# Tanh of the cell into the recurrence's own PSUM columns, the output gate apart from step 96, and work moved around the root of y

### What does this kernel compute?

```python
# ada: modulated linear layer
d = rsqrt(einsum('bi,io->bo', ys * ys, weight * weight) + EPS)
out = einsum('bsi,io->bso', x * ys[:, None, :], weight) * d[:, None, :]
# attention, causal, 16 heads of 8, 4 key heads, ternary weights, rms norms, rotary
y = softmax(mask(q @ k.T * scale)) @ v
x = x + ternary_linear(rms_norm(y), w_proj)
# LSTM over the sequence, one step per position
def step(carry, xw_t):
    prev_h, prev_c = carry
    a = xw_t + prev_h @ Wh
    i, f, o = sigmoid(a[:, :H]), sigmoid(a[:, H:2*H]), sigmoid(a[:, 2*H:3*H])
    g = tanh(a[:, 3*H:])
    next_c = f * prev_c + i * g
    next_h = o * tanh(next_c)
    return (next_h, next_c), next_h
# FFN with fake quantisation of activations and weights (maximum over the whole tensor)
x = x + down(quant(silu(gate(quant(hs))) * up(quant(hs))))
```

### What does the change do?

The cell's tanh of steps 0 to 87 goes to the first 16 columns of its step's slot in PSUM, where the output gate's preactivation was, instead of to `tanh_c` in SBUF. TensorE's first set of a step therefore waits for hidden instead of h_hi up to step 88. The gates' order in the slot becomes output, input, forget, cell candidate, and the output gate's matmul is the last of a set. From step 96 the output gate has its own bank (4), filled at steps 91 to 93, its own tanh and its own semaphores. Before the first step, `values_1` moves into step 1 (bank 4), the projection weights' transpose goes to bank 1, `modulate(3)` is split in two halves around y's transposes, two idle matmuls go, and on ScalarE, VectorE and GpSimd block 1's work is reordered around y's. Some entries of FILLER change.

```diff
...
         o_scaled = sb("o_scaled", [P, B], F32)
-        tanh_c = sb("tanh_c", [P, B], F32)
         h_hi = sb("h_hi", [P, 2, B], F16)
...
         gates_done = sem("gates_done")
+        preact_out = sem("preact_out")
+        out_gate = sem("out_gate")
         products = sem("products")
...
         VALUES_OUT_AT = 7
+        VALUES_1_AT = 1
         FMAX_AT, FROUND_AT, FCLIP_AT, FQ_AT, FQT_AT = 97, 101, 107, 110, 113
         LAST_SLOT = S - 1
+        OUT_FROM, OUT_BANK, OUT_FILL_AT = 96, 4, 91
+        GATE_OUT, GATE_SEQUENCE = 0, (1, 2, 3, 0)
         FILL_SLOT, FILL_FROM = 4, {2: 3}
...
         def tanh_at(t):
-            return bank[APART_BANK][:, 0:B] if t >= APART_FROM else tanh_c[:, :]
+            if t >= APART_FROM:
+                return bank[APART_BANK][:, 0:B]
+            slot = (t % BANK_STEPS) * GATES * B
+            return bank[(t // BANK_STEPS) % 2][:, slot:slot + B]
         FILLER = (
-            1, 2, 3, 1, 2, 1, 2, 1, 2, 2, 3, 0, 1, 2, 0, 3, 2, 0, 0, 1, 1, 0, 0, 3, 2, 0, 2, 3, 1, 2, 3, 3,
+            1, 1, 3, 1, 2, 1, 2, 1, 2, 2, 3, 0, 1, 2, 0, 3, 2, 0, 0, 1, 1, 0, 0, 3, 2, 0, 2, 3, 1, 2, 3, 3,
             1, 2, 1, 2, 1, 2, 1, 2, 2, 3, 2, 2, 1, 1, 1, 3, 2, 4, 0, 1, 1, 2, 2, 3, 2, 0, 1, 3, 1, 2, 3, 3,
-            1, 2, 0, 2, 1, 2, 0, 2, 1, 3, 2, 2, 1, 1, 0, 3, 2, 4, 2, 1, 1, 3, 3, 4, 2, 1, 4, 3, 3, 3, 3, 4,
-            4, 4, 4, 3, 3, 3, 3, 4, 4, 4, 4, 3, 3, 3, 3, 4, 4, 2, 3, 3, 3, 3, 3, 4, 4, 4, 4, 4, 4, 4, 0,
+            1, 2, 0, 2, 1, 2, 0, 2, 1, 3, 2, 2, 1, 1, 0, 3, 2, 4, 2, 1, 1, 3, 3, 4, 2, 1, 4, 2, 2, 2, 3, 4,
+            4, 4, 4, 3, 3, 3, 4, 4, 4, 4, 4, 3, 3, 3, 4, 4, 4, 2, 3, 3, 3, 3, 4, 4, 4, 4, 4, 4, 4, 4, 0,
         )
...
                 turn_add_1(h)
-            row_norms(0)
+            gp.wait_ge(wh_cast, 1)
+            G.tensor_tensor(wh_lo[:, :], wh_sb[:, :], wh_hi[:, :], ALU.subtract).then_inc(wh_split, 1)
             for h in range(2):
                 scale_heads_1(h)
-            gp.wait_ge(wh_cast, 1)
-            G.tensor_tensor(wh_lo[:, :], wh_sb[:, :], wh_hi[:, :], ALU.subtract).then_inc(wh_split, 1)
+            row_norms(0)
             max_parts(1, 0)
...
                     A.activation(v_1[:, :, :, 0:HD],
-                                 bank[5][:, 0:PAIRS * NV].rearrange("p (u g e) -> p u g e", u=PAIRS, e=HD),
+                                 bank[4][:, 0:PAIRS * NV].rearrange("p (u g e) -> p u g e", u=PAIRS, e=HD),
                                  ACT.Copy).then_inc(v_ready, 1)
...
                 y_square(0, T)
-            values_out(0)
-            for h in range(2):
-                upper(1, h, 0)
-                upper(1, h, 1)
+            upper(1, 0, 0)
+            upper(1, 0, 1)
             ac.wait_ge(proj_turned, 1)
-            A.activation(twT[:, 2, :], bank[5][:, 3 * P:3 * P + P // 2].bitcast(BF16), ACT.Copy).then_inc(proj_T_ready, 1)
+            A.activation(twT[:, 2, :], bank[1][:, 3 * P:3 * P + P // 2].bitcast(BF16), ACT.Copy).then_inc(proj_T_ready, 1)
             y_scale(0, 0)
             y_scale(0, 2)
+            ynT_out(0)
+            upper(1, 1, 0)
+            upper(1, 1, 1)
             qkv_out(2, 0)
-            ynT_out(0)
             qkv_out(2, 1)
...
                         queries_out(1, T, 2)
+                if t == VALUES_1_AT + 1:
+                    values_out(0)
                 if t == VALUES_OUT_AT:
...
                     A.activation(fqT[:, 0:2, :, :],
-                                 bank[4][:, 0:2 * IC * P // 2].bitcast(F16).rearrange("p (m c d) -> p m c d", m=2, c=IC),
+                                 bank[3][:, 0:2 * IC * P // 2].bitcast(F16).rearrange("p (m c d) -> p m c d", m=2, c=IC),
                                  ACT.Copy).then_inc(fqT_ready, 1)
...
                 slot = (t % BANK_STEPS) * GATES * B
-                A.activation(gates_sb[:, now, 0:GATES * B], bank[(t // BANK_STEPS) % 2][:, slot:slot + GATES * B], ACT.Tanh,
+                first = B if t >= OUT_FROM else 0
+                A.activation(gates_sb[:, now, first:GATES * B], bank[(t // BANK_STEPS) % 2][:, slot + first:slot + GATES * B], ACT.Tanh,
                              scale=scale).then_inc(gates_done, 1)
+                if t >= OUT_FROM:
+                    ac.wait_ge(preact_out, t - OUT_FROM + 1)
+                    A.activation(gates_sb[:, now, 0:B], bank[OUT_BANK][:, (t - OUT_FROM) * B:(t - OUT_FROM + 1) * B], ACT.Tanh,
+                                 scale=scale).then_inc(out_gate, 1)
                 if t < LAST_SLOT:
...
                 pe.wait_ge(modx_ready, k + 1)
-                if k in (1, 2):
+                if k > 0:
                     pe.wait_ge(modT_ready, k)
-                elif k == 3:
-                    pe.wait_ge(modT_ready, 3)
                 if k >= 1:
...
+
+            def modulate_half(k, h):
+                if h == 0:
+                    pe.wait_ge(modx_ready, k + 1)
+                    pe.wait_ge(modT_ready, k)
+                    claim(LIN_BANKS[k])
+                    emptied[LIN_BANKS[k]] = [(modT_ready, k + 1)]
+                bs = slice(h * B // 2, (h + 1) * B // 2)
+                ins = E.matmul(bank[LIN_BANKS[k]][:, h * BTOK // 2:(h + 1) * BTOK // 2], condw_sb[:, :], mod_x[:, k, bs, :],
+                               start=True, stop=True)
+                if h == 1:
+                    ins.then_inc(lin_ready, 1)
...
-
+                claim(4)
                 for u in range(PAIRS):
...
                             at = 2 * ROWS * i + ROWS * k
-                            ins = E.matmul(bank[5][at:at + ROWS, u * NV:(u + 1) * NV], modT[:, k, batch(1, u // TB, u % TB, i), :],
+                            ins = E.matmul(bank[4][at:at + ROWS, u * NV:(u + 1) * NV], modT[:, k, batch(1, u // TB, u % TB, i), :],
                                            tw_out[:, NQK:NQKV], start=True, stop=True, tile_position=(0, at))
                 ins.then_inc(v_psum, 1)
-                emptied[5] = [(v_ready, 1)]
+                emptied[4] = [(v_ready, 1)]
...
                          start=False, stop=False, skip_group_check=True)
-            claim(5)
-            values_1()
-            modulate(3)
             pe.wait_ge(tern_ready, 2)
-            claim(5)
-            E.transpose(bank[5][:, 3 * P:3 * P + P // 2].bitcast(BF16), tw[:, 2, :], ident_b[:, :]).then_inc(proj_turned, 1)
-            emptied[5] = [(proj_T_ready, 1)]
+            E.transpose(bank[1][:, 3 * P:3 * P + P // 2].bitcast(BF16), tw[:, 2, :], ident_b[:, :]).then_inc(proj_turned, 1)
+            emptied[1] = [(keys_kept, 1), (proj_T_ready, 1)]
+            modulate_half(3, 0)
             turn_block(0)
-            idle(2, 0, keep=True)
+            modulate_half(3, 1)
             project_0(0)
...
                 def products_of(w, h):
-                    for g in range(GATES):
-                        col = (slot * GATES + g) * B
-                        ins = E.matmul(bank[dst][:, col:col + B], w[:, g * P:(g + 1) * P], h[:, part, :],
-                                       start=False, stop=True, skip_group_check=True)
-                    return ins
-                pe.wait_ge(hidden_hi, t)
+                    made = {}
+                    for g in GATE_SEQUENCE:
+                        col, out = (slot * GATES + g) * B, bank[dst]
+                        if g == GATE_OUT and t >= OUT_FROM:
+                            col, out = (t - OUT_FROM) * B, bank[OUT_BANK]
+                        made[g] = E.matmul(out[:, col:col + B], w[:, g * P:(g + 1) * P], h[:, part, :],
+                                           start=False, stop=True, skip_group_check=True)
+                    return made
+                if t <= APART_FROM:
+                    pe.wait_ge(hidden_f, t)
+                else:
+                    pe.wait_ge(hidden_hi, t)
                 products_of(wh_hi, h_hi)
...
                 pe.wait_ge(hidden_lo, t)
-                products_of(wh_hi, h_lo).then_inc(preact, 1)
+                last = products_of(wh_hi, h_lo)
+                if t >= OUT_FROM:
+                    last[GATE_SEQUENCE[-2]].then_inc(preact, 1)
+                    last[GATE_OUT].then_inc(preact_out, 1)
+                else:
+                    last[GATE_OUT].then_inc(preact, 1)
                 chunk = t // BANK_STEPS + 1
...
                     if first <= slot < first + GATES:
-                        fill_piece(1 - dst, chunk, slot - first)
+                        g = GATE_SEQUENCE[slot - first]
+                        if g != GATE_OUT or chunk * BANK_STEPS < OUT_FROM:
+                            fill_piece(1 - dst, chunk, g)
...
                         project(k)
+                if t == VALUES_1_AT:
+                    values_1()
                 if t in VALUES_AT:
...
                                     weigh_pairs(u)
+                if t == OUT_FILL_AT:
+                    claim(OUT_BANK)
```

(26 more changed lines are left out.)

### What does the profiler show before the change?

The page is one execution under the profiler, slowest core; times in us unless marked ns, Lnnn a source line. Parts: engine busy times, 40 slices in busy tenths (PEclk is TensorE's granted clock), DMA queues, the critical chain, the costliest instruction groups (busy, mean ns, idle before and its releaser), DMA issues.

```text
span 301.7 us, 9649 instructions
## 1 busy us (share of the span) xinstructions
PE 268.1 (89%) x3697; PEld 161.6 (54%) x3697; DVE 227.6 (75%) x1095; ACT 170.1 (56%) x540; POOL 46.5 (15%) x97
## 2 busy tenths in 40 slices
PE   6999978998989999999999999988888888887973
PEld 2447755666665656565555666654534444433420
DVE  4698976888878788787788877556667766876995
ACT  6369576765767778667555666545225323225941
POOL 5855450000002000000100000001000000000653
PEclk9999998999999999999999999999999999999998
DMA  4700000000000000000000000000000000000004
GB/s 104 214 4 2 0 3 2 3 4 0 4 4 2 2 1 4 3 0 3 2 2 3 2 2 3 3 0 2 0 3 2 0 3 1 2 2 1 0 0 139
DMA packets 3917, 4.05 MB, mean 13 GB/s; under 512 B 1184, under 2 KB 2720, under 8 KB 3872
## 3 DMA queue, kind: packets, MB, share of 16 engines
q1 hardware_dynamic: 3504, 3.28, 4.0%
q10 hardware_dynamic: 368, 0.16, 0.2%
HBM read 2.40 MB, written 1.05 MB: 11 GB/s over the span
## 4 chain that ended last, share of the span: by engine, by line
PE 42%; DVE 34%; ACT 15%; issue 6%; DMA 1%; ACTq 0%; DVEq 0%
PE bank L1471 15%; PE bank L1533 6%; DVE h_hi L2050 6%; DVE gates_sb L2044 5%; DVE prod L2041 5%; DVE neg_max L1812 5%; ACT gates_sb L1016 4%; ACT tanh_c L1021 4%; ACT bank L1021 2%; DVE h_lo L2055 2%; PE bank L1351 2%; PE bank L1208 2%; PE bank L1269 2%; PE bank L1358 1%; DMA w_nat<-w_qkv 1%
## 5 line engine op out<-in xcount | busy, mean ns | idle before, releaser
L1533 PE MATMUL bank<-ident_b,zero_w 128*128 128x512 bf16 x277 | 79.5, 383 | 0.0
L1016 ACT ACTIVATE gates_sb<-bank 128x64 f32<-128x64 f32 x128 | 28.6, 223 | 61.9 <-PE bank L1471 60.2
L1471 PEld LDWEIGHTS bank<-h_hi,wh_hi 128*128 128x128 f16 x508 | 22.3, 96 | 67.2 <-DVE h_hi L2050 64.4
L1471 PE MATMUL bank<-h_hi,wh_hi 128*128 128x16 f16 x508 | 32.6, 172 | 18.4 <-DVE h_hi L2050 17.3
L2041 DVE SCALAR_TENSOR_TENSOR prod<-gates_sb 128x32 f32<-128x32 f32 x128 | 24.3, 190 | 21.4 <-ACT gates_sb L1016 16.0
L1533 PEld LDWEIGHTS bank<-ident_b,zero_w 128*128 128x128 bf16 x277 | 22.8, 98 | 18.7 <-issue 7.8
L1471 PE MATMUL bank<-h_lo,wh_hi 128*128 128x16 f16 x508 | 32.7, 172 | 0.2 <-DVE h_lo L2055 0.2
L1021 ACT ACTIVATE tanh_c<-gates_sb 128x16 f32<-128x16 f32 x88 | 19.0, 216 | 23.8 <-DVE gates_sb L2044 20.8
L1471 PE MATMUL bank<-h_hi,wh_lo 128*128 128x16 f16 x508 | 31.0, 169 | 0.0
L1351 PE MATMUL bank<-x1T,wx_sb 128*128 128x128 f32 x128 | 29.2, 314 | 0.0
L2050 DVE TENSOR_TENSOR h_hi<-o_scaled,tanh_c 128x16 f16<-128x16 f32 x88 | 15.5, 176 | 17.0 <-ACT tanh_c L1021 16.5
(11 more groups left out here) (272 smaller groups left out, 510.3 us busy)
## 6 DMA issues: line engine op xcount, KB each, us to landing
xT_sb<-xT SPq DMA_DIRECT2D x4, 256.0 KB, 4.6
outT<-probs SPq DMA_DIRECT2D x3, 256.0 KB, 2.5
wh_sb<-Wh SPq DMA_DIRECT2D x1, 256.0 KB, 2.5
wx_sb<-Wx SPq DMA_DIRECT2D x1, 256.0 KB, 4.7
outT<-probs SPq DMA_DIRECT2D x2, 128.0 KB, 3.1
ffn_nat<-w_down SPq DMA_DIRECT2D x1, 176.0 KB, 3.0
ffn_nat<-w_gate SPq DMA_DIRECT2D x1, 128.0 KB, 3.3
ffn_nat<-w_up SPq DMA_DIRECT2D x1, 128.0 KB, 2.9
```

Of the source, the lines that this page charges most:

```text
L1016: A.activation(gates_sb[:, now, 0:GATES * B], bank[(t // BANK_STEPS) % 2][:, slot:slot + GATES * B], ACT.Tanh, scale=scale).then_inc(gates ...
L1471: ins = E.matmul(bank[dst][:, col:col + B], w[:, g * P:(g + 1) * P], h[:, part, :], start=False, stop=True, skip_group_check=True)
L1533: E.matmul(bank[1 - ((t + 1) // BANK_STEPS) % 2][:, :], zero_w[:, :], ident_b[:, :].unsqueeze(1).broadcast_to([P, 4, P]), start=False, sto ...
```

### How long did it take before?

| | us |
|---|---|
| time, median of 3 runs (lowest, highest) | 301.65 (301.02, 303.3) |
| profiled execution, its own time | 303.51 |
| profiled execution, its span | 301.7 |
| TensorE busy in the span | 268.1 (89%) |
| VectorE busy | 227.6 (75%) |
| ScalarE busy | 170.1 (56%) |
| GpSimd busy | 46.5 (15%) |

### What was predicted before the run?

The step's own chain was taken to bind where the change acts, TensorE's own work in some steps. 301.65 - 2.8 (tanh) - 1.2 (output gate) - 0.3 (head) = 297.35, with fillers 297.6 us, range 295.2 to 300.6.

### Did it help?

Run time went down by 1.6%.

| | before | after |
|---|---|---|
| time, median (us) | 302.41 (301.02 to 303.3, 4 runs) | 296.94 (296.75 to 297.48, 4 runs) |
| ratio after / before, 95% interval | | 0.9835 (0.9807 to 0.9863) |
| profiled execution, its own time and its span (us) | 303.51, 301.7 | 296.81, 295.0 |
| TensorE, VectorE, ScalarE, GpSimd busy (us) | 268.1, 227.6, 170.1, 46.5 | 260.8, 225.8, 171.8, 46.8 |

The change made the kernel 1.65% faster by the ratio, 5.0 us (4.1 to 5.8); the medians differ by 5.5 us.

What follows compares the result with a forecast made beforehand.

Steps and rivals of the forecast that it cites:

- Tanh into PSUM: Steps 0 to 87: the cell's tanh in PSUM saves 0.04 us a step, 3.5 in all, 2.8 us counted.
- The wait for hidden is free: TensorE's first set, up to step 88: waiting for hidden, 0.09 us after h_hi, costs almost nothing, given 0.1 us of slack.
- strongest counter-case: Slack before the third set is missing; the wait costs 0.09 us in 88 steps, 7.9 us: 305.2 us; no separate chance.
- The output gate apart: From step 96: gates' tanh starts 0.025 us earlier and reads 48 columns, 0.015 us less; 1.2 us over 31 steps.
- The head: Ahead of the first step: root 1.0 us earlier, partly lost to moved stacks and values 1 in step 1; 0.3 us counted.
- Values 1 in step 1: Values 1, moved out of the head, return in step 1, where TensorE binds; no size of its own.
- ScalarE's moved stacks: Block 1's stacks, moved behind the root, keep ScalarE busy past the first gates' new time; no size of their own.
- Fillers that now bind: In the steps: fillers on TensorE that now bind give a little back, taking the forecast from 297.35 to 297.6 us.

### Why was the prediction right in its steps and short at the head?

The forecast was 297.6 us from 301.65, 4.05 us less; measured were 296.94 from 302.41, 5.5 us less, ratio 0.9835 (0.9807 to 0.9863). The time itself came closer, to 0.7 us, than the gain did (4.05 for 5.5), because the median of before that the forecast started from was 0.8 us lower: that part is luck.

**Main cause.** The time went down mainly because most steps of the recurrence became shorter. Up to step 87 the cell's tanh is written to PSUM in 187 ns instead of to SBUF in 216, and a step bound by its own chain takes 1.72 us instead of 1.76; from step 96 on the gates' tanh no longer waits for or reads the output gate, and a step takes 1.68 to 1.69 instead of 1.72 to 1.73. Of the 5.5 us, 3.0 are steps 4 to 88, 1.1 steps 97 to 126, and 1.3 the head, the work ahead of the first step together with steps 1 to 3.

**Tanh into PSUM: right.** Forecast was 2.8 us, from ScalarE's 216 ns into SBUF against 187 into PSUM and 0.01 from VectorE's read. It was 3.0 in the trace: in the bound steps around 65 to 85 h_hi starts 0.22 us after the cell's tanh instead of 0.25, and h_lo comes 0.01 earlier after h_hi. With the tanh alone put back into SBUF, steps 3 to 88 took 152.24 us, as before (152.25), against 149.25, and the kernel took 300.84 us instead of 296.94. The Trainium skill, "ScalarE: Activation LUTs", section "Step-by-step: what each stage is for", has it that PSUM is the lower-latency place for an activation's result; the trace agrees, 187 ns against 216.

**The wait for hidden is free: right.** TensorE's first set of four matmuls now waits for hidden, issued 0.09 us after h_hi. The forecast put that wait into 0.1 us of slack ahead of the third set. In the kernel after, the third set's weights load 0.51 us after h_hi, and before it was 0.52, though the first set's load 0.07 later. With the tanh back in SBUF and the wait for hidden kept, steps 3 to 88 took 152.24 us; with the tanh in SBUF and the wait for h_hi, both with the new order of the gates, they took 152.33. The forecast's strongest counter-case, 0.09 us in each of 88 steps and 305.2 us, is out.

**The output gate apart: right.** Forecast 1.2 us; with it alone undone, steps 96 to 126 took 52.12 us as before instead of 50.99, and the kernel 297.92 us instead of 296.94. The gates' tanh of 48 columns takes 211 ns, that of 64 takes 224, 0.013 us less where an estimated 0.015 was counted, and it starts 0.79 us after h_hi instead of 0.82, 0.03 where 0.025 was counted.

**The head: the term that was mis-sized.** The prediction counted 0.3 us there: the root (block 0's y and its projection, which the first step needs) 1.0 earlier, most of it returned by the work on block 1 that ScalarE now does behind it and by values 1 (block 1's first values, on TensorE) in step 1. The traces show 1.3. With only the work ahead of the first step, and values 1, as in the kernel after, the time was 0.9949 of before (0.992 to 0.9979), 1.5 us. Two things were read wrongly.
- The root came 1.9 us earlier from the last untouched norm to y's transposes (7.20 us against 9.12), not 1.0. The prediction doesn't name GpSimd's new order. GpSimd had stood idle 6.53 us for y's squares with the scaling of block 1's heads behind them, and ScalarE's stacks need those heads; done first, the stacks fill ScalarE's wait for the norms. With GpSimd's order put back alone the transposes came 0.87 us later, 1.05 ahead of before, about the 1.0 that was counted. With its new order alone in the kernel before, they came 0.79 later than before and the kernel was slower (1.004, 1.0017 to 1.0062), as VectorE, slowed beside GpSimd, put TensorE's values 1 off by 0.79 and ScalarE still waited for them.
- Values 1 in step 1 cost little or nothing of themselves. With only the head changed, in an execution at full clock, steps 1 to 3 took 5.29 us with them, three bound steps of 1.76; with GpSimd's order of before put back, also at full clock there, they took 5.27, 0.11 above three of 1.72. In the profiled executions of before and after a stretch of 3.4 us at half clock falls on these steps; there steps 1 to 3 took 6.44 us with values 1 and 6.05 without. So 0.39 us came back there, under the half clock. With the whole head of before and the new steps they took 6.04 under it, so the shorter steps are not what made the difference.

What it said of ScalarE's moved stacks was right in kind, but the loss lay mostly on VectorE. The first gates' tanh started 1.24 us after x1's products (45.05 against 43.81) instead of 1.16; VectorE's first product then started 0.45 us after it (45.50 against 45.05), where before it was 0.26. Ahead of the product stood two reductions of VectorE (`qk_r<-sq`), which had waited for ScalarE's late squares:

```profile
44.70 0.88 DVE L1762 TENSOR_REDUCE qk_r<-sq 128x40 f32<-128x320 f32 x2 [0.65 <-ACT sq L758]
45.05 0.21 ACT L1026 ACTIVATE gates_sb<-bank 128x64 f32<-128x64 f32 x1
45.50 0.18 DVE L2087 SCALAR_TENSOR_TENSOR prod<-gates_sb 128x32 f32<-128x32 f32 x1
```

From y's transposes to step 0's h_hi 0.23 us of the 1.92 were lost; with the 0.39 of steps 1 to 3 that leaves the 1.30.

**Fillers that now bind** were said to give a little back, 0.25 us. Of steps 4 to 88, 62 took at most 1.77 us before; 55 of them take 1.72 or 1.73 after, and seven 1.74 to 1.77, about 0.2 us in all. Whether fillers hold those seven is not shown.

**What stays open.** Why step 17 takes up to 0.28 us more with GpSimd's old order and the new steps (in one such kernel TensorE paused 0.18 us ahead of it, released by nothing that the profile shows), and why the clock rose later in the profiled execution of before (at 12.6 us and not at 10.0, worth 1.19 us at the last untouched norm, in code that both share), are not settled. Nor is what sets the place of the half clock: with GpSimd's order of before it fell on the root, and TensorE had waited 1.82 us there, but the kernel before waited 1.62 us at the same place and kept its full clock until 50.2.

### What carries over to other kernels?

In a chain of short operations, ask of every wait what the consumer needs last: a wait added to an early input costs nothing while a later input of the same consumer has more slack than the wait is long. When work is moved out of an engine's way, follow its inputs to the engine that makes them: what stands behind an unrelated wait in an in-order queue (here GpSimd's scaling behind y's norms) decides whether the move pays, and half of such a move can be a loss. Compare two traces from the last point that the change can't have touched, not from the start of the span.

### What did the runs show of the hardware?

- VectorE slowed down beside GpSimd: a 128x80 tensor_tensor took 1.16 us beside GpSimd's 1.16 us subtraction, 0.24 without it; two 128x128 tensor_scalar took 1.47 us beside GpSimd's multiplications and 0.48 without. The Trainium skill, "SBUF — State Buffer", section "SBUF: two separate sides", has it that a VectorE instruction with two SBUF inputs and a GpSimd one that reads SBUF need a shared pair of ports, which one of them holds exclusively for its whole instruction. The trace agrees: the slowed operation ends at 35.72, within 0.1 us of GpSimd's (35.63).
- TensorE's granted clock was halved, 1.2 for 2.4 GHz, for one stretch of 3.4 us early in the steps in six of nine profiled executions. With GpSimd's order of before put back it fell while TensorE waited 1.82 us ahead of the root, and the stretch was 6.8 us long and lay on the root; with six matmuls of zeros ahead of the transposes it lay on the steps again, step 126 came 0.67 us earlier after the same norm, and the time was 298.06 us instead of 299.13, on another chip. With GpSimd's new order alone in the kernel before it lay from 46.2 to 49.6 and again from 53.0 on. The one profiled execution without it, with only the head changed, took 300.01 us and was the fastest of twelve with a median of 301.39.
